# A relational graph network with attention on one Trainium2 core: another order of the steps of a tile, fewer TensorE signals, and a landing wait at each fourth group of gathers

## The chip, the cores and the metric

The kernel runs on 1 core of one Trainium2 chip. The metric is the device time of one execution in microseconds. A core has five engines that run their own instruction streams and meet at semaphores: TensorE (PE), VectorE (DVE), ScalarE (ACT), GpSimd (POOL) and SyncE (SP). Transfers run on 16 DMA engines and are issued here by SyncE, ScalarE and GpSimd.

## The reference

6250 nodes with 256 features, 106250 edges (50000 random pairs both ways, and one loop for each node), sorted by destination. First a relational layer norm block with three graph layers, then an attention block. Cut to what matters:

```python
h = jnp.maximum(_layernorm(x), 0.0)
for l in range(3):                                  # R = 8 relations
    xr = jnp.einsum('nd,rde->rne', h, W_rel[l])      # one table row per node and relation
    msg = xr[edge_type, src]                         # a gather of 1 KB rows
    agg = segment_sum(msg, dst, num_segments=N)
    h = relu(agg + h @ W_root[l] + bias[l])
x = x + h
h = relu(_layernorm(x)) @ Wv + bv
c = leaky_relu((h @ wq + bq)[src] + (h @ wk + bk)[dst])
attn = softmax of c over the edges of one destination
x = x + segment_sum(h[src] * attn, dst)
```

## The kernel before

Nodes are cut into NT = 49 tiles of 128. An opening stage normalises x, and for each tile multiplies by the 8 relation matrices and stores a table with 8 x 256 numbers a node (1 MB a tile) in HBM. Then come three relational passes l = 0, 1, 2 and the attention stage. Loop edges are taken out of the edge list; what is left, sorted by destination, stands in 787 chunks of 128 edges.

**Gathers.** `gather_pass` (L665) runs on GpSimd. It gathers one chunk (128 rows of 1 KB, in attention 1040 B) with one indirect DMA at L676. Four chunks make a group; there are GROUPS = 197 groups and a ring with places for RINGS = 10 groups in SBUF. `landed[n % RINGS]` counts what has landed, `quad_done` what TensorE has summed. From the tenth group on GpSimd waits until the group ten before has been summed (L672) or, in attention, released (L674). In attention (l == L) it also waits, ahead of every second group, until the group before has landed (L669, L670). A pass starts when the tables of the pass before are stored (`wait_tables`, L680).

**One tile of a relational pass.** TensorE sums each chunk into a window of 32 nodes with a 0/1 mask as weights (`sum_windows`, L1745, matmuls at L1755). Two groups make a pair, which ScalarE copies to SBUF (`keep_pairs`, L1496). A tile needs seven groups; mostly two new pairs (four groups) a tile (`new_pairs`, L94; tile 0 four pairs, tile 34 three, tiles 1 and 48 one). `sum_tile` (L1760) adds the groups of tile i with masks into PSUM; VectorE adds the root part to it (`sum_up`, L1231), TensorE turns the result (`turn_sum`, L1773), ScalarE applies relu (`relu_turned`, L1444), and TensorE multiplies by the next weights (`transform`, L1649): four banks of 512 columns for the 8 relations and a fifth, half bank for the root part, with a signal for each. ScalarE copies three banks to `stage` (`keep_bank`, L1505), VectorE the fourth (`evacuate`, L910). VectorE also adds the loop edges bank by bank to `root` (`add_loops`, L932) and the fifth bank (L926). SyncE stores the table of the tile (`store_next`, L835).

**The order, written out by hand.** TensorE per i (L1779): half of the new pairs of tile i, turn of i-1, the other half, transform of i-1, sum of i. VectorE per i (L1247): `sum_up` of i, masks of i+2, in the first pass the loop edges of tile i+1 from the old table (`add_first_loops`, L945), `next_table` of i (which is `evacuate`). ScalarE per i (L1519): the same order as TensorE. SyncE per i (L859): in the first pass the features of i and the old table of i (`load_features`, L818, `load_back`, L824), then the store of i-2. The third pass ends in `to_h` (L1794) instead of `transform`, and stores the smaller h table.

Of the kernel before, what the change touches and what calls it, by code (L numbers as in the profile page):

```python
# [20 lines left out]
def gnn_program(nc, x, src, dst, etype, w_rel, w_root, bias, wv, bv, wq, bq, wk, bk, out):  # L21
# [63 lines left out]
    def pairs_to(t):  # L85
        return (first_quad(t) + SPAN - 1) // PAIR + 1 if t >= 0 else 0
# [5 lines left out]
        return max(t for t in range(NT) if first_quad(t) // PAIR <= p) + 1  # L92

    def new_pairs(t):  # L94
        pairs = range(pairs_to(t - 1), pairs_to(t))
        half = (len(pairs) + 1) // 2
        return pairs[:half], pairs[half:]

    assert WINDOW * GROUP == P and pairs_to(NT - 1) == NP and GROUPS >= SPAN
    assert all(pairs_to(t) - first_quad(t) // PAIR <= SUM_RING for t in range(NT))  # L100
# [33 lines left out]
    with ctx:  # L134
# [343 lines left out]
        def _(pool):  # L478
# [186 lines left out]
            def gather_pass(l, table, width):  # L665
                if l:
                    pool.wait_ge(quad_done, l * GROUPS)
                for n in range(GROUPS):
                    if l == L and n and n % 2 == 0:  # L669
                        pool.wait_ge(landed[(n - 1) % RINGS], 16 * gathers_to(l, n - 1))  # L670
                    if n >= RINGS and l < L:
                        pool.wait_ge(quad_done, l * GROUPS + n - RINGS + 1)  # L672
                    elif n >= RINGS:
                        pool.wait_ge(released, n - RINGS + 1)  # L674
                    for c in chunks_of(n):
                        pool.indirect_dma_start(  # L676
                            slot(c % RING, width), None, table,
                            bass.IndirectOffsetOnAxis(ap=code[:, c:c + 1], axis=0)).then_inc(landed[n % RINGS], 16)
# [203 lines left out]
        def _(dve):  # L882
# [27 lines left out]
            def evacuate(l, i, use, b, first=False, bias_at=False):  # L910
                q = R // 2 - 1
                if not first:
                    add_loops(l, i, use, b, range(0, R - 2))
                dve.wait_ge(transformed[b], CREDIT + NB * use + q + 1)
                dve.wait_ge(stored[b], table_stored(l, b, use))
                nc.vector.tensor_copy(stage[:, b, 512 * q:512 * (q + 1)], bank[q][:, :]).then_inc(evacuated[q], 1)  # L916
                if first:
                    if bias_at:
                        dve.wait_ge(weights_loaded, weights_of(0))
                    nc.vector.tensor_copy(root[:, i, :], bias_row[:, :]).then_inc(evacuated[NB - 1], 1)  # L920
                    return
                add_loops(l, i, use, b, range(R - 2, R))
                dve.wait_ge(transformed[b], CREDIT + NB * use + NB)
                settle(dve, loops_done((l - 1) * NT + i, R))
                dve.wait_ge(root_step, loops_done((l - 1) * NT + i, R))
                nc.vector.tensor_tensor(root[:, i, :], bank[NB - 1][:, 0:D], root[:, i, :], ALU.add  # L926
                                        ).then_inc(evacuated[NB - 1], 1)

            def loop_weight(i, t):
                return loops[:, bass.ds(i, 1), t]  # L930
# [1 line left out]
            def add_loops(l, i, use, b, types):  # L932

                for t in types:
                    if t % 2 == 0 and t // 2 < R // 2 - 1:
                        settle(dve, CREDIT + l * NT + i + 1)
                        dve.wait_ge(evacuated[t // 2], CREDIT + l * NT + i + 1)
                    if t:
                        settle(dve, loops_done((l - 1) * NT + i, t))
                        dve.wait_ge(root_step, loops_done((l - 1) * NT + i, t))  # L940
                    nc.vector.scalar_tensor_tensor(root[:, i, :], bank[t // 2][:, t % 2 * D:(t % 2 + 1) * D], loop_weight(i, t),  # L941
                                                   root[:, i, :] if t else bias_row[:, :], ALU.mult, ALU.add
                                                   ).then_inc(root_step, 1)

            def add_first_loops(i, j, b):  # L945
# [279 lines left out]
            def conv_head(l):  # L1225
                for q in (0, NB - 1):
                    dve.wait_ge(evacuated[q], CREDIT + NT * (l + 1))
                with dve.If(nb > 0):
                    further(dve, lambda k, i: far_conv_block((l * nb + k) * NT + i, k, i))

# [10 lines left out]
            for l in range(L - 1):  # L1241
                conv_head(l)
                first_masks(l)
                dve.wait_ge(weights_loaded, weights_of(l + 1))
                if l == 0:
                    add_first_loops(0, 0, 0)
                for i in range(NT):  # L1247
                    j, b = divmod(i, 2)
                    sum_up(l, i, j, b)
                    upcoming_masks(l, i + 2)  # L1250
                    if l == 0 and i + 1 < NT:
                        add_first_loops(i + 1, (i + 1) // 2, 1 - b)
                    next_table(l, i, j, b)

            conv_head(L - 1)
            first_masks(L - 1)
# [186 lines left out]
        def _(act):  # L1443
# [59 lines left out]
                    nc.scalar.copy(pair_sums(p)[:, 0:width], pair_ps[p % 2][:, 0:width]).then_inc(pair_kept, 1)  # L1503

            def keep_bank(l, use, b, q):  # L1505
                act.wait_ge(transformed[b], CREDIT + NB * use + q + 1)
# [9 lines left out]

            for l in range(L - 1):
                conv_head(l)
                for i in range(NT + 1):  # L1519
                    early, late = new_pairs(i) if i < NT else ((), ())  # L1520
                    keep_pairs(l, early)
# [4 lines left out]
                    keep_pairs(l, late)  # L1526
# [4 lines left out]
            conv_head(L - 1)  # L1531
            for i in range(NT + 1):
                early, late = new_pairs(i) if i < NT else ((), ())
                if i:
                    deviation(NT + i - 1)
                keep_pairs(L - 1, early)
# [3 lines left out]
                keep_pairs(L - 1, late)  # L1540

            def lower_score(c, i, b):
                part = columns(scores[b], c)
# [96 lines left out]
        def _(pe):  # L1640
# [7 lines left out]

            def transform(step, use, b, banks, first=False, lead=False, between=None):  # L1649
                found = None  # L1650
                if banks[0] == 0:
                    pe.wait_ge(xT_ready[b], use + 1)
                for q in banks:
                    pe.wait_ge(evacuated[q], CREDIT + step)
# [5 lines left out]
                    for k in range(K):  # L1660
                        last = nc.tensor.matmul(bank[q][:, 0:width], xT[:, b, k, :],  # L1661
                                                weights[:, k, 512 * q:512 * q + width],
                                                start=(k == 0), stop=(k == K - 1))
                    last.then_inc(transformed[b], 2 if first and q == NB - 2 else 1)
                    if q == 0 and between:
                        found = between()
                return found

            AHEAD = list(range(NB - 2))
            REST = list(range(NB - 2, NB))  # L1670
            FIRST_REST = REST[:-1]

            def tile_before_layers(j, b):
                transform(2 * j + b, j, b, AHEAD, lead=True)
# [70 lines left out]
            def sum_windows(l, pairs):  # L1745
                for p in pairs:
                    if l or p > 1:
                        pe.wait_ge(pair_kept, l * NP + p - 1 if p > 1 else l * NP)
                    for q in range(PAIR * p, min(PAIR * (p + 1), GROUPS)):
# [3 lines left out]
                        for c in chunks_of(q):  # L1753
# [22 lines left out]
            for l in range(L - 1):  # L1776
                far_conv(l)
                pe.wait_ge(weights_loaded, weights_of(l + 1))
                for i in range(NT + 1):  # L1779
                    early, late = new_pairs(i) if i < NT else ((), ())  # L1780
# [5 lines left out]
                    if i:  # L1786
                        transform((l + 1) * NT + i - 1, (l + 1) * USES[b] + j, b, AHEAD + REST)
                    if i < NT:
                        sum_tile(l, i, i // 2, i % 2)

            far_conv(L - 1)
            pe.wait_ge(params_loaded, 16 * (5 + K))

            def to_h(j, b):  # L1794
# [4 lines left out]
                                            start=(k == 0), stop=(k == K - 1))  # L1799
                last.then_inc(h_ready[b], 1)  # L1800

            for i in range(NT + 1):
                early, late = new_pairs(i) if i < NT else ((), ())
                sum_windows(L - 1, early)
                if i:
                    j, b = divmod(i - 1, 2)
                    turn(L * USES[b] + j, b)
                sum_windows(L - 1, late)
                if i:
                    to_h(j, b)  # L1810
                if i < NT:
                    sum_tile(L - 1, i, i // 2, i % 2)

            def turn_scores(b, c):
                for s in slots_of(c):
# [98 lines left out]
```

## Time and profile before

| | us |
|---|---|
| median of 3 runs | 4712.99 (4710.78 to 4715.3) |
| profiled execution | 4720.85 |
| its span, first to last instruction | 4719.1 |
| opening stage, to the first gather | 375.3 |
| relational pass 1, 2, 3, first to last gather | 1017.0, 1005.6, 1008.8 |
| without a gather after pass 1, 2, 3 | 40.3, 36.9, 24.5 |
| attention, first to last gather | 1178.9 |
| after the last gather | 31.9 |

The page gives the busy time of each engine and its share of the span; the chain of work that ended last, followed back from the last instruction; groups of instructions by line; and transfers by line. In a chain "issue" is time in which an engine waited for nothing that the profile shows. The table by stage cuts the span at the first and last gather of each pass.

### The profile page before, as it was taken

How to read it: one execution, taken by the hardware profiler on the slowest of the kernel's cores; microseconds unless marked ns; L12 is line 12 of the kernel's file. 1: busy time of each engine (PE TensorE's matmuls, PEld its weight loads, DVE VectorE, ACT ScalarE, POOL GpSimd, SP SyncE). 2: the span in 40 equal slices, each digit the busy share in tenths (PEclk: the TensorE clock that was granted, in tenths of full speed). 3: DMA queues.
4: the chain of work that ended last, by engine and by line, in shares of the span. 5: the costliest groups of instructions: out<-in, count | busy, mean ns of one | idle time of the engine just before them, and what ended most of it. 6: DMA issues, size and time to landing. Idle time of an engine off the chain costs nothing.

```text
span 4719.1 us, 48875 instructions
## 1 busy us (share of the span) xinstructions
PE 3233.6 (69%) x14171; PEld 1925.4 (41%) x14171; DVE 1885.9 (40%) x4736; ACT 1234.9 (26%) x2949; POOL 3138.4 (67%) x3305
## 2 busy tenths in 40 slices
PE   9997777887785777777774444444436666666666
PEld 4444444443342334333342222222225555555555
DVE  4545555554452333333331222222224444444444
ACT  2231111111111111111110000000016665656565
POOL 1136777777766777777757777777756666666664
PEclk9997888888887888888886666666667887788888
DMA  6545666666654444444443444444433333333332
GB/s 217 184 177 196 202 215 215 206 213 205 201 186 145 156 157 155 149 156 147 156 137 111 116 115 116 117 116 115 116 92 99 101 101 101 101 99 100 100 101 78
DMA packets 239997, 680.99 MB, mean 144 GB/s; under 512 B 60188, under 2 KB 111988, under 8 KB 215028
## 3 DMA queue, kind: packets, MB, share of 16 engines
q0 software_dynamic: 152400, 419.03, 31.2%
q1 hardware_dynamic: 73256, 245.85, 13.9%
q10 hardware_dynamic: 14076, 12.93, 1.0%
q8 instruction: 124, 2.03, 0.2%
q14 instruction: 141, 1.16, 0.1%
HBM read 501.99 MB, written 175.58 MB: 144 GB/s over the span
## 4 chain that ended last, share of the span: by engine, by line
POOL 59%; issue 20%; PE 11%; DMA 8%; DVE 1%; ACT 0%; POOLq 0%; DVEq 0%; SPq 0%; ACTq 0%
POOL ring L676 59%; PE bank L1661 9%; DMA ring<-h_table,code 6%; DMA ring<-table,code 2%; PE both_sums L1769 1%; PE pair_ps L1755 1%; PE turn_root L1646 0%; PE pair_ps L1866 0%; PE turn_root L1661 0%; PE both_sums L1766 0%; DMA table<-stage 0%; DVE stage L916 0%; PE bank L1798 0%; DVE z L907 0%; DVE stats L896 0%
## 5 line engine op out<-in xcount | busy, mean ns | idle before, releaser
L676 POOL DMA_INDIRECT ring<-table,code x2361 | 2312.6, 979 | 840.7 <-issue 750.9
L1661 PE MATMUL bank<-wide,xT 128*128 128x512 f32 x2352 | 1193.7, 665 | 3.6 <-ACT xT L1447 3.6
L1755 PE MATMUL pair_ps<-ring,masks 128*32 128x256 f32 x4722 | 464.8, 487 | 1046.9 <-DMA ring<-table,code 1041.7
L676 POOL DMA_INDIRECT ring<-h_table,code x787 | 749.5, 952 | 453.8 <-issue 233.3
L1661 PEld LDWEIGHTS bank<-wide,xT 128*128 128x128 f32 x2352 | 491.5, 216 | 655.4 <-issue 650.0
L1503 ACT COPY masks<-pair_ps 128x512 f32<-128x512 f32 x297 | 173.5, 584 | 1895.2 <-PE pair_ps L1755 1895.2
L1755 PEld LDWEIGHTS pair_ps<-ring,masks 128*32 128x32 f32 x4722 | 122.6, 120 | 1271.4 <-issue 1193.8
L1866 PE MATMUL pair_ps<-ring,stage 128*128 x1764 | 515.8, 443 | 0.6 <-ACT stage L1583 0.6
L1769 PE MATMUL both_sums<-masks 128*128 128x256 f32 x2058 | 485.8, 389 | 1.6 <-ACT masks L1503 1.6
L1373 DVE TENSOR_SCALAR masks<-masks,ring 128x128 f32<-128x128 f32 x882 | 202.0, 308 | 615.4 <-SPq L805 558.5
L1769 PEld LDWEIGHTS both_sums<-masks 128*128 128x128 f32 x2058 | 411.2, 200 | 66.9 <-issue 3.3
L1866 PEld LDWEIGHTS pair_ps<-ring,stage 128*128 128x128 f32 x1764 | 383.7, 230 | 56.1 <-issue 0.9
L941 DVE SCALAR_TENSOR_TENSOR root<-bank,loops,root 128x256 f32<-128x256 f32 x686 | 331.1, 483 | 168.2 <-ACT stage L1509 125.5
L1816 PE MATMUL bank<-ident,masks 128*128 128x128 f32 x931 | 176.8, 320 | 285.7 <-DVE wide L1308 223.1
L941 DVE SCALAR_TENSOR_TENSOR root<-bank,loops,bias_row 128x256 f32<-128x256 f32 x98 | 47.4, 484 | 746.9 <-ACT stage L1509 746.7
L1509 ACT COPY stage<-bank 128x512 f32<-128x512 f32 x294 | 172.3, 586 | 499.9 <-PE bank L1661 499.9
L1261 DVE TENSOR_TENSOR stage<-both_sums,root 128x256 f32<-128x256 f32 x49 | 20.8, 425 | 674.4 <-PE both_sums L1769 674.4
L1544 ACT ACTIVATE wide<-bank,low_key 128x512 f32<-128x512 f32 (+1 forms) x245 | 162.9, 665 | 459.6 <-PE bank L1816 459.5
L1567 ACT ACTIVATE masks<-node_row,local 128x128 f32<-128x128 f32 x931 | 281.9, 393 | 0.0
L1816 PEld LDWEIGHTS bank<-ident,masks 128*128 128x128 f32 x931 | 125.9, 163 | 349.1 <-issue 337.8
L1822 PE MATMUL bank<-ident,wide 128*128 128x128 f32 x931 | 179.0, 324 | 115.4 <-ACT wide L1577 115.4
L951 DVE SCALAR_TENSOR_TENSOR root<-back,loops,root 128x256 f32<-128x256 f32 x392 | 192.6, 491 | 12.3
(247 smaller groups left out, 2663.9 us busy)
## 6 DMA issues: line engine op xcount, KB each, us to landing
table<-stage SPq DMA_DIRECT2D x144, 1024.0 KB
back<-table SPq DMA_DIRECT2D x49, 1024.0 KB, 7.5
ring<-table,code POOLq DMA_INDIRECT x2361
ring<-h_table,code POOLq DMA_INDIRECT x787
h_table<-stage SPq DMA_DIRECT2D x49, 130.0 KB, 2.6
back<-h_table ACTq DMA_DIRECT2D x49, 130.0 KB
features<-xT SPq DMA_DIRECT2D x49, 128.0 KB, 4.0
first_T<-features SPq DMA_DIRECT2D x49, 128.0 KB, 3.5
```

The lines of the kernel that those rows point to most:

```text
L676: pool.indirect_dma_start(slot(c % RING, width), None, table, bass.IndirectOffsetOnAxis(ap=code[:, c:c + 1], axis=0)).then_inc(landed[n % ...
L941: nc.vector.scalar_tensor_tensor(root[:, i, :], bank[t // 2][:, t % 2 * D:(t % 2 + 1) * D], loop_weight(i, t), root[:, i, :] if t else bia ...
L951: nc.vector.scalar_tensor_tensor(root[:, i, :], back[:, b, t * D:(t + 1) * D], loop_weight(i, t), root[:, i, :], ALU.mult, ALU.add).then_i ...
L1373: last = nc.vector.tensor_scalar(masks[:, b, s, :], masks[:, b, s, :], -FAR, source, ALU.mult, ALU.add)
L1503: nc.scalar.copy(pair_sums(p)[:, 0:width], pair_ps[p % 2][:, 0:width]).then_inc(pair_kept, 1)
L1567: last = nc.scalar.activation(masks[:, b, s, :], node_row[:, :], ACT.Abs, scale=-1.0, bias=local[:, bass.ds(i, 1), s])
L1661: last = nc.tensor.matmul(bank[q][:, 0:width], xT[:, b, k, :], weights[:, k, 512 * q:512 * q + width], start=(k == 0), stop=(k == K - 1))
L1755: last = nc.tensor.matmul(pair_ps[p % 2][at_row:at_row + WINDOW, q % PAIR * D:(q % PAIR + 1) * D], window_masks(k)[:, c % CHUNKS_AT_ONCE, ...
L1769: last = nc.tensor.matmul(sum_ps[b][:, 0:D], masks[:, b, s, :], quad_sums(first_quad(i) + s), start=(s == 0 and l > 0), stop=(s == SPAN - 1))
L1816: last = nc.tensor.transpose(score_ps[c % 2][:, s % GROUP * P:(s % GROUP + 1) * P], masks[:, b, s, :], ident[:, :])
L1822: last = nc.tensor.transpose(attn_ps[c % 2][:, s % GROUP * P:(s % GROUP + 1) * P], scores[b][:, s * P:(s + 1) * P], ident[:, :])
L1866: last = nc.tensor.matmul(pair_ps[b][:, 0:D], attn_slot(s), at_offset(where[0][s]) if s < SLOTS else own_rows[:, b, 0:D], start=(s == 0), ...
```

## The change

The order of the steps of a tile changes in all three passes, on TensorE, VectorE and ScalarE. TensorE: windows of tile 0 ahead of the loop; then per i the turn of i-1, the sum of i, the windows of i+1, the transform of i-1. The transform takes the root half bank first and signals once, behind the last bank, for all five (`ROOT_FIRST`); a pair of groups signals `quad_done` once. The turn waits until the root half bank of the tile before is read. VectorE takes the table of i-1 after the sum of i, and begins it with the root part and the bias. ScalarE follows TensorE. In `gather_pass` a landing wait stands ahead of every fourth group in the relational passes; attention keeps its own at every second.

```diff
     def new_pairs(t):
-        pairs = range(pairs_to(t - 1), pairs_to(t))
-        half = (len(pairs) + 1) // 2
-        return pairs[:half], pairs[half:]
+        return range(pairs_to(t - 1), pairs_to(t))
...
                 for n in range(GROUPS):
-                    if l == L and n and n % 2 == 0:
+                    if n and n % (2 if l == L else 4) == 0:
                         pool.wait_ge(landed[(n - 1) % RINGS], 16 * gathers_to(l, n - 1))
...
                 if not first:
+                    dve.wait_ge(transformed[b], CREDIT + NB * use + 1)
+                    nc.vector.tensor_tensor(root[:, i, :], bank[NB - 1][:, 0:D], bias_row[:, :], ALU.add
+                                            ).then_inc(evacuated[NB - 1], 1)
                     add_loops(l, i, use, b, range(0, R - 2))
-                dve.wait_ge(transformed[b], CREDIT + NB * use + q + 1)
+                dve.wait_ge(transformed[b], CREDIT + NB * use + (q + 1 if first else q + 2))
...
                 add_loops(l, i, use, b, range(R - 2, R))
-                dve.wait_ge(transformed[b], CREDIT + NB * use + NB)
-                settle(dve, loops_done((l - 1) * NT + i, R))
-                dve.wait_ge(root_step, loops_done((l - 1) * NT + i, R))
-                nc.vector.tensor_tensor(root[:, i, :], bank[NB - 1][:, 0:D], root[:, i, :], ALU.add
-                                        ).then_inc(evacuated[NB - 1], 1)
...
                     if l == 0 and i + 1 < NT:
                         add_first_loops(i + 1, (i + 1) // 2, 1 - b)
-                    next_table(l, i, j, b)
+                    if i:
+                        next_table(l, i - 1, (i - 1) // 2, 1 - b)
+                next_table(l, NT - 1, PAIRS, 0)
...
-                    last.then_inc(transformed[b], 2 if first and q == NB - 2 else 1)
+                    if banks != ROOT_FIRST:
+                        last.then_inc(transformed[b], 2 if first and q == NB - 2 else 1)
+                    elif q == banks[-1]:
+                        last.then_inc(transformed[b], NB)
...
+            ROOT_FIRST = [NB - 1, *range(NB - 1)]
...
-                        last.then_inc(quad_done, 1)
+                    last.then_inc(quad_done, min(PAIR * (p + 1), GROUPS) - PAIR * p)
...
+                sum_windows(l, new_pairs(0))
                 for i in range(NT + 1):
-                    early, late = new_pairs(i) if i < NT else ((), ())
-                    sum_windows(l, early)
                     if i:
                         j, b = divmod(i - 1, 2)
+                        pe.wait_ge(evacuated[NB - 1], CREDIT + (l + 1) * NT + i - 1)
                         turn_sum(l, j, b)
-                    sum_windows(l, late)
-                    if i:
-                        transform((l + 1) * NT + i - 1, (l + 1) * USES[b] + j, b, AHEAD + REST)
                     if i < NT:
                         sum_tile(l, i, i // 2, i % 2)
+                    if i + 1 < NT:
+                        sum_windows(l, new_pairs(i + 1))
+                    if i:
+                        transform((l + 1) * NT + i - 1, (l + 1) * USES[b] + j, b, ROOT_FIRST)
...
```

The third pass (L1802) and the loops of ScalarE (L1517, L1532) change in the same way; `keep_bank` waits one count further, and the first step of `add_loops` adds to `root` rather than to the bias.

## Rows read from the trace of the kernel before

**Rows 1.** The page, busy time of each engine, its share of the span, and instructions.

```profile
PE 3233.6 (69%) x14171; PEld 1925.4 (41%) x14171; DVE 1885.9 (40%) x4736; ACT 1234.9 (26%) x2949; POOL 3138.4 (67%) x3305
```

**Rows 2.** The page, the chain that ended last, shares of the span by engine.

```profile
POOL 59%; issue 20%; PE 11%; DMA 8%; DVE 1%; ACT 0%; POOLq 0%; DVEq 0%; SPq 0%; ACTq 0%
```

**Rows 3.** Table by stage: length, then busy us of each engine, clock, DMA.

```profile
375.32:1392.30 1016.98, 786.94 (x3524) 431.87 (x3524) 528.96 (x1094) 151.31 (x282) 777.35 (x787) 0.85 0.63 208
1392.30:1432.62 40.32, 35.42 (x114) 19.31 (x114) 22.88 (x48) 7.00 (x13) 0.00 (x0) 0.96 0.25 99
1432.62:2438.23 1005.61, 742.00 (x3241) 377.80 (x3242) 321.00 (x604) 151.87 (x283) 766.02 (x787) 0.82 0.48 154
...
2475.11:3483.89 1008.78, 457.51 (x2506) 249.72 (x2507) 248.63 (x747) 89.01 (x192) 769.17 (x787) 0.66 0.41 115
...
3508.38:4687.24 1178.86, 788.42 (x3630) 641.85 (x3631) 554.44 (x1689) 703.37 (x1873) 749.52 (x787) 0.81 0.37 100
```

**Rows 4.** Groups by line on POOL: count, busy us, mean ns, idle before, releasers.

```profile
L676 POOL DMA_INDIRECT ring<-table,code x2361 | 2312.6, 979 | 840.7 <-issue 750.9 <-DMA table<-stage 81.6 <-PE pair_ps L1755 8.2
L676 POOL DMA_INDIRECT ring<-h_table,code x787 | 749.5, 952 | 453.8 <-issue 233.3 <-DMA ring<-h_table,code 219.6 <-SPq L816 0.9
```

**Rows 5.** Timeline of the second pass: start us, us, what, [idle before].

```profile
1890.80 0.95 POOL L676 DMA_INDIRECT ring<-table,code  x1 [0.30 <-issue]
...
1893.72 1.08 PE L1755 MATMUL pair_ps<-ring,masks 128*32 128x256 f32 x8 [3.60 <-DMA ring<-table,code]
```

**Rows 6.** Waits of POOL: waited for, us in total, times, longest.

```profile
POOL ring L676 <- DMA ring<-h_table,code: 219.6, 98, 3.2
...
POOL ring L676 <- PE pair_ps L1755: 8.2, 27, 0.3
```

**Rows 7.** Timeline of POOL at the start of attention.

```profile
3517.15 0.95 POOL L676 DMA_INDIRECT ring<-h_table,code  x1 [0.30 <-issue]
3520.14 0.95 POOL L676 DMA_INDIRECT ring<-h_table,code  x1 [2.04 <-DMA ring<-h_table,code]
...
3580.28 0.95 POOL L676 DMA_INDIRECT ring<-h_table,code  x1 [3.17 <-DMA ring<-h_table,code]
```

**Rows 8.** Pieces of the chain that ended last, in order of time.

```profile
1619.13 5.53 DMA ring<-table,code
...
3517.15 2.73 DMA ring<-h_table,code
```

**Rows 9.** Timeline of the first pass, a group's last gather and its matmuls.

```profile
1304.30 0.95 POOL L676 DMA_INDIRECT ring<-table,code  x1 [0.30 <-issue]
...
1311.11 1.08 PE L1755 MATMUL pair_ps<-ring,masks 128*32 128x256 f32 x8 [5.00 <-DMA ring<-table,code]
```

**Rows 10.** Timeline of the first pass, one tile on VectorE and TensorE.

```profile
900.05 4.21 DVE L951 SCALAR_TENSOR_TENSOR root<-back,loops,root 128x256 f32<-128x256 f32 x8
...
908.20 8.88 PE L1661 MATMUL bank<-wide,xT 128*128 128x512 f32 x16
...
917.11 0.69 DVE L916 COPY stage<-bank 128x512 f32<-128x512 f32 x1
...
917.72 1.06 DVE L941 SCALAR_TENSOR_TENSOR root<-bank,loops,root 128x256 f32<-128x256 f32 x2
917.78 1.03 PE L1766 MATMUL both_sums<-first_root,first_T 128*128 128x256 f32 x4
...
918.64 3.19 PE L1769 MATMUL both_sums<-masks 128*128 128x256 f32 x14
```

**Rows 11.** The page, DMA issues: count, KB each, us from issue to landing.

```profile
back<-table SPq DMA_DIRECT2D x49, 1024.0 KB, 7.5
```

**Rows 12.** Timeline between the first and second pass.

```profile
1421.24 7.13 PE L1661 MATMUL bank<-wide,xT 128*128 128x512 f32 x16 [0.47 <-ACT xT L1447]
```

**Rows 13.** Timeline of the second pass, a gather beside VectorE's masks.

```profile
1621.11 1.08 DVE L971 SCALAR_TENSOR_TENSOR masks<-row_node,node_row 128x896 f32<-128x896 f32 x1
1621.63 1.38 POOL L676 DMA_INDIRECT ring<-table,code  x1 [0.30 <-issue]
```

More of the change, by code:

```diff
@@ L937, in add_loops @@
                         dve.wait_ge(evacuated[t // 2], CREDIT + l * NT + i + 1)
-                    if t:
+                    if t == 0:
+                        dve.wait_ge(evacuated[NB - 1], CREDIT + l * NT + i + 1)
+                    else:
                         settle(dve, loops_done((l - 1) * NT + i, t))
@@ L941, in add_loops @@
                     nc.vector.scalar_tensor_tensor(root[:, i, :], bank[t // 2][:, t % 2 * D:(t % 2 + 1) * D], loop_weight(i, t),
-                                                   root[:, i, :] if t else bias_row[:, :], ALU.mult, ALU.add
+                                                   root[:, i, :], ALU.mult, ALU.add
                                                    ).then_inc(root_step, 1)
@@ L1227, in conv_head @@
                     dve.wait_ge(evacuated[q], CREDIT + NT * (l + 1))
+                if l:
+                    dve.wait_ge(root_step, loops_done((l - 1) * NT + NT - 1, R))
                 with dve.If(nb > 0):
@@ L1505, in keep_bank @@
             def keep_bank(l, use, b, q):
-                act.wait_ge(transformed[b], CREDIT + NB * use + q + 1)
+                act.wait_ge(transformed[b], CREDIT + NB * use + q + 2)
                 if q == 0:
@@ L1518, in _ @@
                 conv_head(l)
+                keep_pairs(l, new_pairs(0))
                 for i in range(NT + 1):
-                    early, late = new_pairs(i) if i < NT else ((), ())
-                    keep_pairs(l, early)
                     if i:
@@ L1525, in _ @@
                         relu_turned(use, b, transformed[b], NB * use)
-                    keep_pairs(l, late)
+                    if i + 1 < NT:
+                        keep_pairs(l, new_pairs(i + 1))
                     if i:
@@ L1531, in _ @@
             conv_head(L - 1)
+            keep_pairs(L - 1, new_pairs(0))
             for i in range(NT + 1):
-                early, late = new_pairs(i) if i < NT else ((), ())
-                if i:
-                    deviation(NT + i - 1)
-                keep_pairs(L - 1, early)
                 if i:
@@ L1539, in _ @@
                     relu_turned(L * USES[b] + j, b, h_ready[b], j)
-                keep_pairs(L - 1, late)
+                if i < NT:
+                    deviation(NT + i)
+                if i + 1 < NT:
+                    keep_pairs(L - 1, new_pairs(i + 1))
             def lower_score(c, i, b):
@@ L1650, in transform @@
                 found = None
-                if banks[0] == 0:
+                if banks[0] in (0, NB - 1):
                     pe.wait_ge(xT_ready[b], use + 1)
@@ L1669, in _ @@
             AHEAD = list(range(NB - 2))
-            REST = list(range(NB - 2, NB))
-            FIRST_REST = REST[:-1]
+            FIRST_REST = [NB - 2]
+            ROOT_FIRST = [NB - 1, *range(NB - 1)]
             def tile_before_layers(j, b):
@@ L1778, in _ @@
                 pe.wait_ge(weights_loaded, weights_of(l + 1))
+                sum_windows(l, new_pairs(0))
                 for i in range(NT + 1):
-                    early, late = new_pairs(i) if i < NT else ((), ())
-                    sum_windows(l, early)
                     if i:
                         j, b = divmod(i - 1, 2)
+                        pe.wait_ge(evacuated[NB - 1], CREDIT + (l + 1) * NT + i - 1)
                         turn_sum(l, j, b)
-                    sum_windows(l, late)
-                    if i:
-                        transform((l + 1) * NT + i - 1, (l + 1) * USES[b] + j, b, AHEAD + REST)
                     if i < NT:
                         sum_tile(l, i, i // 2, i % 2)
+                    if i + 1 < NT:
+                        sum_windows(l, new_pairs(i + 1))
+                    if i:
+                        transform((l + 1) * NT + i - 1, (l + 1) * USES[b] + j, b, ROOT_FIRST)
             far_conv(L - 1)
@@ L1800, in to_h @@
                 last.then_inc(h_ready[b], 1)
+            sum_windows(L - 1, new_pairs(0))
             for i in range(NT + 1):
-                early, late = new_pairs(i) if i < NT else ((), ())
-                sum_windows(L - 1, early)
                 if i:
@@ L1807, in _ @@
                     turn(L * USES[b] + j, b)
-                sum_windows(L - 1, late)
+                if i < NT:
+                    sum_tile(L - 1, i, i // 2, i % 2)
+                if i + 1 < NT:
+                    sum_windows(L - 1, new_pairs(i + 1))
                 if i:
                     to_h(j, b)
-                if i < NT:
-                    sum_tile(L - 1, i, i // 2, i % 2)
             def turn_scores(b, c):
```

## Prediction, made before the changed kernel ran

> **What bounds the kernel now.** I read the share of busy time first, then the chain that ended last, then the busy time by stage, and only then single instructions. The busy shares alone settle little: TensorE 69%, GpSimd 67% [rows 1]. The chain settles it: GpSimd's gathers at L676 hold 59% of the span and a further 20% is "issue", GpSimd between two gathers; TensorE holds 11% [rows 2]. The table by stage shows where. Each of the three relational passes is one unbroken run of 787 gathers (1016.98, 1005.61 and 1008.78 us), and between two passes stands a stretch without any gather, 40.32 us in the first case [rows 3]. A gather in such a pass takes 979 ns on average [rows 4] and the next starts 0.30 us after its end [rows 5]: 787 x (0.979 + 0.30) = 1007 us, the length of a pass. So in the passes GpSimd never waits for anything that matters (its waits for TensorE's release of a ring place come to 8.2 us in all, 0.3 at most [rows 6]); TensorE, VectorE and ScalarE follow the data and have slack: TensorE is busy 787, 742 and 458 us of about 1010.
>
> The attention stage (1178.86 us for the same 787 gathers [rows 3]) is the reader's key to this change, for there GpSimd already waits for a landing ahead of every second ring group. Its gathers are a little shorter, 952 ns [rows 4], and yet the stage is 170 us longer. The rows show why: the eighth gather starts at 3517.15, and the next not at 3518.40 but at 3520.14, after 2.04 us of idleness in place of 0.30; a later one shows 3.17 [rows 7]. Such waits come to 219.6 us over 98 times [rows 6].
>
> **The change, part by part.**
>
> *Landing waits.* With GROUPS = 197, n = 4, 8, ..., 196 gives 49 waits a pass, 147 in three passes. Each comes straight ahead of a gather, names the group whose last gather was issued just before, and so can be passed only when that gather has landed. GpSimd executes in order: what is queued behind the wait is the next 16 gathers, and behind those the window sums of TensorE, so the whole pass. Cost of one: the landing, 2.73 us from the start of the gather [rows 8], plus the 0.26 to the next start (3520.14 - 3517.15 = 2.99), less the 1.25 that one gather takes anyway: 1.74 us [rows 7]. Over the 98 waits of attention the mean is 219.6 / 98 - 0.30 = 1.94 [rows 6]. That the same holds in a relational pass is seen where TensorE stands waiting for a group in the second one: its last gather starts at 1890.80 and the matmul on it at 1893.72, 2.92 later [rows 5].
>
> *By pass.* Third pass: only small transfers beside the gathers, as in attention: 49 x 1.95 = 96 us. Second pass: a 1 MB table store each tile. A gather started just behind one lands in 5.53 us [rows 8], which would make a wait 4.54. When do they meet? Four groups are a tile's share of gathers, so the wait falls at a fixed place of TensorE's tile: for tiles up to 34 after the second of the four groups, later after the last (one tile takes three pairs there). In the first case the transform starts some 13 us after GpSimd's restart and ends at 22; the store goes out 4 to 5 us after that, early in the next round, and is over when the wait comes at 19. In the second the store goes out at about 14, close to the wait. I take the quiet row for 34 waits (1.82) and 2.3 for 15: 98 us, 2.0 each; bounds 1.74 and 4.54. First pass: besides the store it loads 1 MB of the old table back per tile. Beside this a group's last gather started at 1304.30 reaches TensorE only at 1311.11, 6.81 later [rows 9], so a wait may cost from 1.74 to 5.7 (6.81 - 1.1, as 2.92 stands to the 1.82 used below). By the same timing most of this traffic is over before the wait, but it lasts longer; I take 2.9, nearer to the quiet end: 142 us. Sum: 96 + 98 + 142 = 336 us. All waits at the quiet price give 147 x 1.74 = 256; the busy price throughout the first pass alone would add (5.7 - 2.9) x 49 = 137.
>
> Of the landing the Trainium skill, "DMA: Bandwidth & Descriptors", section "Anatomy of one DMA — SWDGE (gpsimd) path", gives a fit of about 2.0 us plus bytes over 436e3: for the 128 KB of a gather some 2.3 us, an estimate by that page. By it a wait would be 0.43 us cheaper and the sum 63 us smaller; the measured 2.73 [rows 8] decides, and I keep the row.
>
> *New order on TensorE.* Turn of i-1, sum of i, windows of i+1, transform of i-1, in place of windows, turn, windows, transform, sum. The amount of work is the same. It lies beside the gathers: one tile of the first pass needs 8.88 us for the transform's four banks and some 1 for its fifth, 3.19 + 1.03 for the sum with its root part [rows 10], at most 4 x 1.08 for four groups of windows [rows 5] and some 1 for the turn, 19.4 us together, while 16 gathers take 20.5 and a wait on top. Price within a pass: nothing, cover 1 us a tile and the wait. Were that cover gone, every us would cost 49 a pass.
>
> *Five signals a tile.* The transform now signals once, after its fifth bank, and each pair of groups once. The four table copies so start after the transform rather than within it, and the last waits on VectorE for the root addition and six loop steps (0.53 us each) and takes 0.69 itself, 4.4 us in all [rows 10]. A ring place is released up to one group (5 us) later; GpSimd runs ten groups (50 us) ahead at most. Inside a pass both are covered; the ends of signals themselves are below what a row shows, 0 to 1 us a tile, all beside the gathers.
>
> *VectorE.* It now takes table i-1 after the sum of i, and in the first pass after the 8 first-step sums of i+1. That moves the store of a table, and the SyncE queue is in order: behind the store wait the load of the features and the load back, which the next first-step sums need. So in the first pass a new loop is closed: first-step sums 4.21, root addition, six steps and copy 4.4 [rows 10], SyncE's three issues some 1.1, load back 7.5 [rows 11]: 17 us a tile, under the 20.5 of the gathers. The 7.5 was measured with 4 us between store and load back; issued at once behind it perhaps 10, so 20. Covered, but thinly.
>
> *Between passes* nothing is covered. Behind the last landing there now remain three transforms where two to three stood: one takes 8.88 [rows 10] while the clock is partly down, the last before the boundary took 7.13 [rows 12]. One more transform and the late copy (8.88 + 4.4, so +13, the changed gaps between sums about cancelling), less the three gathers that now come after the last wait (-3.8): +9 at each of two table boundaries. Ahead of attention the step behind the landing is the short one to h, and the sum comes sooner: -3. Together +15; bounds 0 and +25.
>
> *Gathers.* Mask steps on VectorE lengthen some gathers: one that starts while L971 runs takes 1.38 instead of 0.95 us [rows 13]. Against attention's mean this is 2361 x (979 - 952 ns) = 64 us in all [rows 4]. If the masks fell into GpSimd's new waits, this much would come back; by my timing they fall some 5 us after a restart, so I count 0, bound -64. The Trainium skill, "SBUF — State Buffer", in its diagram notes on the two sides, calls the pair of ports shared by VectorE and GpSimd an exclusive lock. The row agrees.
>
> Sum: 336 + 15 = 351 us. On the profiled execution, 4720.85 us, that gives 5072; this execution stood 7.9 us above the median of the three runs, so 5064 on the median's scale.
>
> **The rivals.**
> (a) The first pass binds elsewhere: the loop of store, load back and first-step sums, or landings at the busy price. With 14 us for the load back a tile takes 24.1 where the gathers with a wait take 23.4: +35 us; with landings at 6.81 throughout +137. Together or in part: about 5100 to 5200. For it: the thin cover. Against: the load back's 7.5.
> (b) Cheaper waits: all quiet (256) and the 64 us of long gathers half hidden: 4713 + 256 + 10 - 32 = about 4947 to 4990. For it: a pausing GpSimd leaves the queues emptier. Against: attention pauses more often and still shows 1.94.
> (c) The other side, faster: the wait finds its group landed already, because GpSimd stands there for a ring place anyway, and the masks run in these pauses. The place is the release wait right behind the new one. Price then: +15 - 64, so about 4664; it decides for faster where a wait costs less than (64 - 15) / 147 = 0.33 us. Against it: release waits of 0.3 us at most [rows 6].
> (d) The waits don't bite, because the count asked for has long been reached. Then only the boundaries show: 4728, slower by 0.3%, or about no change with some of the 64 us. The count is that of all gathers of that ring place up to the group just issued, so I see no room for it.
>
> **How the numbers follow.** Forecast 0.73, (a) 0.12, (b) 0.10, (c) 0.03, (d) 0.02. The forecast's own spread, from the bounds of landing and boundaries, is about 5000 to 5130; with parts of (a) and (b) the range for 8 in 10 is 4950 to 5180. About 0.2% (9 us) is what a measurement of this kernel can tell from no change. Slower 0.95, faster 0.03, same 0.02.
>
> **What would show it.** In the profile after: 147 idle gaps of about 2.0 to 2.3 us ahead of L676 in the passes, ended by the landing of ring, summing to about 336 + 147 x 0.3 = 380 us; passes of about 1159, 1104 and 1105 us; a first boundary of 49 us; the first 375 us and the attention stage as they were. Wrong, if the gaps are absent or TensorE's release or the load back ends them (a, c), or if gaps in the first pass are as short as in the third.

## The result, and the profile after

The changed kernel takes 5053.13 us, median of 8 runs (5045.71 to 5056.68), against 4716.68 us of the kernel before in the same measurement (8 runs, 4709.85 to 4723.89): a ratio of 1.0712, 95% interval 1.07 to 1.0723. It is slower by 336 us; 5064 had been forecast.

The table by stage of the changed kernel, cut at the first and last gather of each pass as in [rows 3] (length, then busy us of PE, PEld, DVE, ACT and POOL, granted clock, DMA share, GB/s):

```profile
375.81:1529.40 1153.59, 797.59 (x3516) 452.43 (x3517) 521.19 (x1088) 141.94 (x279) 776.24 (x787) 0.83 0.55 182
1529.40:1585.58 56.18, 41.48 (x124) 22.43 (x122) 25.72 (x53) 7.59 (x16) 0.01 (x1) 0.93 0.27 99
1585.58:2680.61 1095.03, 739.57 (x3224) 385.05 (x3225) 309.07 (x594) 141.07 (x279) 766.14 (x787) 0.83 0.44 140
2680.61:2729.46 48.85, 38.00 (x115) 19.57 (x114) 22.06 (x45) 7.49 (x16) 0.00 (x1) 0.95 0.23 90
2729.46:3819.04 1089.58, 471.74 (x2505) 276.07 (x2506) 248.03 (x740) 88.81 (x192) 761.31 (x787) 0.65 0.37 107
3819.04:3842.77 23.73, 12.30 (x50) 8.49 (x49) 10.63 (x44) 9.18 (x27) 0.00 (x1) 0.79 0.12 35
3842.77:5024.28 1181.51, 783.38 (x3626) 638.17 (x3627) 555.22 (x1689) 701.81 (x1872) 747.31 (x787) 0.82 0.37 100
```

Compare with [rows 3], and with the lengths in the table of the profile before. The passes have grown from 1016.98, 1005.61 and 1008.78 us to 1153.59, 1095.03 and 1089.58: +136.6, +89.4 and +80.8, together 306.8. The stretches without a gather grew from 40.3, 36.9 and 24.5 to 56.18, 48.85 and 23.73: +27.1. Attention stands at 1181.51 against 1178.86. With these 2.7 us, 0.5 more in the opening and 1.2 less behind the last gather, that is the whole difference of the two spans, 5054.9 - 4719.1 = 335.8 us. TensorE's busy time in a pass hardly moved, nor did GpSimd's (776 us against 777 in the first pass): work was not added, the passes were stretched.

What stretched them stands in the groups and the waits of GpSimd (now at L674), which answer to [rows 4] and [rows 6]. First the groups by line, then who GpSimd waited for (us in total, times, longest):

```profile
L674 POOL DMA_INDIRECT ring<-table,code x2361 | 2303.7, 976 | 1183.8 <-issue 720.8 <-DMA ring<-table,code 359.8 <-DMA table<-stage 100.5
L674 POOL DMA_INDIRECT ring<-h_table,code x787 | 747.3, 950 | 457.9 <-issue 231.5 <-DMA ring<-h_table,code 224.6 <-SPq L814 1.8
```

```profile
POOL ring L674 <- DMA ring<-table,code: 359.8, 147, 7.4
POOL ring L674 <- DMA ring<-h_table,code: 224.6, 98, 4.1
```

147 waits for the landing of a gather have come in, 359.8 us; less the 0.30 that stood between two gathers anyway, 359.8 - 147 x 0.30 = 316 us, of which the passes show 307, as the gathers themselves took 9 us less (2312.6 - 2303.7). Attention's 98 waits are as they were.

The single gaps show two prices. One wait in the middle of the first pass and one near its end, timeline of the changed kernel (start, us, what, idle time before and what ended it):

```profile
903.42 0.93 SPq L825 DMA_DIRECT2D back<-table  x1
...
913.07 4.13 DVE L949 SCALAR_TENSOR_TENSOR root<-back,loops,root 128x256 f32<-128x256 f32 x8 [7.66 <-DMA back<-table]
...
916.40 1.10 POOL L674 DMA_INDIRECT ring<-table,code  x1 [2.03 <-DMA ring<-table,code]
```

```profile
1411.88 1.03 SPq L825 DMA_DIRECT2D back<-table  x1
...
1420.62 4.15 DVE L949 SCALAR_TENSOR_TENSOR root<-back,loops,root 128x256 f32<-128x256 f32 x8 [6.80 <-DMA back<-table]
...
1421.04 0.94 POOL L674 DMA_INDIRECT ring<-table,code  x1 [5.15 <-DMA ring<-table,code]
```

At 916.40 the gap is 2.03 us, the same as in attention [rows 7]: the load back issued at 903.42 had arrived at 913.07, when VectorE begins on it, before the last gather of the group had even started (913.41). At 1421.04 the gap is 5.15: here the load was issued at 1411.88 and arrives at 1420.62, almost at the same time as the group. Over the first pass the 49 landing gaps split cleanly: the first 36 have a mean of 2.17 us (1.99 to 3.44), the last 13 one of 5.64 (4.41 to 7.37). At all 13 the load back was issued 2.4 to 3.8 us ahead of the group's last gather, and GpSimd started again 0.4 to 0.9 us after VectorE had begun on the loaded rows. The three longest of the 36 (3.44, 2.80 and 2.67) are those where the load arrived 1.4 to 3.0 us after that last gather had started. In the second pass the two means are 2.07 and 2.31, in the third 2.14 and 2.06.

Between the first and second pass the chain that ended last shows what lengthened the stretch (start, us, what; the longer pieces of it):

```profile
1518.81 6.65 DMA ring<-table,code
...
1528.68 7.49 PE bank L1663 x16
...
1540.27 0.69 DVE stage L917
1541.88 7.61 DMA back<-table
...
1560.77 6.88 PE bank L1663 x16
...
1570.71 6.88 PE bank L1663 x16
...
1581.68 0.69 DVE stage L917
1582.39 2.33 DMA table<-stage
```

The last group with a wait behind it lands at 1525.5. Behind it stand four transforms (the prediction counted three): tile 45's (1528.68), 46's (not on the chain), 47's (1560.77) and 48's (1570.71, the counterpart of [rows 12]); in the old order the first transform behind this landing was that of tile 46, so there is one more, as the prediction had it. Two things more are on the chain: the copy of the fourth bank (1540.27), 4 us after its transform ended, and the load back of the last tile (1541.88), which SyncE could issue only behind the store that waited for that copy. The load back's time from issue to landing has become (page, DMA issues; [rows 11] before):

```profile
back<-table SPq DMA_DIRECT2D x49, 1024.0 KB, 8.9
```

### The profile page after: what moved, and what is told of

The parts are those of the page before. It is cut to its first block, busy times and chain, and to the rows that moved or that the text cites. A ratio compares the mean times of both kernels' runs of the same rounds, so it can differ in the third digit from the quotient of the medians.

```text
span 5054.9 us, 49161 instructions
## 1 busy us (share of the span) xinstructions
PE 3262.8 (65%) x14171; PEld 1981.4 (39%) x14171; DVE 1876.6 (37%) x4736; ACT 1215.4 (24%) x2949; POOL 3126.8 (62%) x3305
## 4 chain that ended last, share of the span: by engine, by line
POOL 52%; issue 19%; DMA 16%; PE 10%; DVE 2%; ACT 0%; POOLq 0%; SPq 0%; DVEq 0%; ACTq 0%
POOL ring L674 52%; DMA ring<-table,code 10%; PE bank L1663 8%; DMA ring<-h_table,code 6%; PE both_sums L1774 1%; DMA back<-table 1%; PE turn_root L1663 0%; PE turn_root L1648 0%; PE pair_ps L1760 0%; DVE root L939 0%; DVE root L949 0%; PE pair_ps L1872 0%; DVE stage L917 0%; DMA table<-stage 0%; PE both_sums L1771 0%
## 5 line engine op out<-in xcount | busy, mean ns | idle before, releaser
L674 POOL DMA_INDIRECT ring<-table,code x2361 | 2303.7, 976 | 1183.8 <-issue 720.8
L1760 PE MATMUL pair_ps<-ring,masks 128*32 128x256 f32 x4722 | 442.2, 473 | 1260.8 <-DMA ring<-table,code 1233.9
L1663 PE MATMUL bank<-wide,xT 128*128 128x512 f32 x2352 | 1111.7, 627 | 0.5 <-ACT xT L1449 0.5
L674 POOL DMA_INDIRECT ring<-h_table,code x787 | 747.3, 950 | 457.9 <-issue 231.5
L1774 PE MATMUL both_sums<-masks 128*128 128x256 f32 x2058 | 531.3, 415 | 2.2 <-ACT masks L1505 2.2
L1774 PEld LDWEIGHTS both_sums<-masks 128*128 128x128 f32 x2058 | 434.5, 216 | 71.7 <-issue 4.4
L939 DVE SCALAR_TENSOR_TENSOR root<-bank,loops,root 128x256 f32<-128x256 f32 x784 | 378.4, 483 | 90.2 <-ACT stage L1511 19.3
L912 DVE TENSOR_TENSOR root<-turn_root,bias_row 128x256 f32<-128x256 f32 x98 | 41.6, 425 | 963.7 <-PE bank L1663 963.3
L1511 ACT COPY stage<-bank 128x512 f32<-128x512 f32 x294 | 153.3, 594 | 874.5 <-PE bank L1663 874.5
L1282 DVE TENSOR_TENSOR stage<-bank,bv_row 128x256 f32<-128x256 f32 x49 | 20.8, 425 | 632.7 <-PE bank L1804 632.7
```

Source lines behind the costliest of these rows:

```text
L674: pool.indirect_dma_start(slot(c % RING, width), None, table, bass.IndirectOffsetOnAxis(ap=code[:, c:c + 1], axis=0)).then_inc(landed[n % ...
L1774: last = nc.tensor.matmul(sum_ps[b][:, 0:D], masks[:, b, s, :], quad_sums(first_quad(i) + s), start=(s == 0 and l > 0), stop=(s == SPAN - 1))
```

## The experiments

**Order and signals without the waits.**

```diff
-                    if n and n % (2 if l == L else 4) == 0:
+                    if l == L and n and n % 2 == 0:
```

> The changed kernel without the 147 landing waits of the relational passes; its order of steps and its signals stay. Theory (the waits on GpSimd are the cost, order and signals cost only between the passes): the passes fall back to about 1017, 1006 and 1009 us, the stretches without a gather stay some 30 us longer in sum than before, so about 4748 us against 4717 before. Rival (the order with its load back behind the store binds the first pass): the first pass stays 30 to 60 us longer than before, 4780 to 4810 us.

Measured: 4747.86 us, ratio to the kernel before 1.0067 (1.0055 to 1.0079). Table by stage, the three passes and the stretch behind each:

```profile
374.98:1390.97 1015.99, 773.42 (x3502) 451.54 (x3502) 518.12 (x1080) 142.89 (x278) 776.39 (x787) 0.85 0.62 206
1390.97:1453.92 62.95, 46.24 (x136) 25.40 (x136) 29.91 (x61) 8.17 (x17) 0.00 (x0) 0.88 0.26 95
1453.92:2456.99 1003.07, 714.16 (x3214) 380.22 (x3218) 308.32 (x594) 140.46 (x278) 763.42 (x787) 0.86 0.48 153
2456.99:2509.26 52.27, 41.73 (x128) 21.85 (x128) 21.73 (x45) 8.08 (x17) 0.00 (x0) 0.93 0.22 84
2509.26:3515.00 1005.74, 473.39 (x2500) 279.30 (x2501) 247.56 (x739) 88.87 (x191) 766.17 (x787) 0.66 0.40 115
3515.00:3541.04 26.04, 14.58 (x56) 10.27 (x54) 11.05 (x45) 9.20 (x27) 0.00 (x1) 0.76 0.11 33
```

Each pass is as long as before, to about 3 us; so the thin cover of the load back in the first pass holds, and order and signals cost nothing inside a pass. The stretches between are 22.7, 15.4 and 1.5 us longer than in the kernel before. So the waits carry some nine tenths of the change, 5053 - 4748 = 305 us, and the rest lies between the passes.

**The waits in the old order.** The kernel before with only this line of the change:

```diff
-                    if l == L and n and n % 2 == 0:
+                    if n and n % (2 if l == L else 4) == 0:
```

> The kernel before with the landing wait ahead of each fourth group in the relational passes and nothing else of the change. Theory: 147 gaps of 2.0 us and more ahead of gathers, third pass about 1090 to 1095, second about 1095 to 1105, first 1110 to 1160 according to where store and load back fall; stretches between passes as before; 5000 to 5050 us. Rival (the order or the signals of the change make the time): 4720 to 4760 us.

Measured: 4982.61 us, ratio 1.0573 (1.0557 to 1.0588). The three passes, and the wait:

```profile
376.03:1491.43 1115.40, 811.23 (x3535) 439.90 (x3536) 530.14 (x1098) 151.76 (x283) 771.45 (x787) 0.82 0.57 190
1528.36:2619.03 1090.67, 750.28 (x3243) 379.62 (x3244) 321.08 (x604) 151.75 (x283) 765.24 (x787) 0.79 0.44 142
2653.93:3746.90 1092.97, 482.35 (x2510) 277.80 (x2511) 246.04 (x747) 85.90 (x192) 767.55 (x787) 0.65 0.37 106
```

```profile
POOL ring L676 <- DMA ring<-table,code: 320.0, 147, 3.7
```

The second and third pass grow by 85.1 and 84.2 us, about as in the changed kernel (89.4 and 80.8). The first grows by 98.4 instead of 136.6: its first 36 gaps have a mean of 2.11 us, its last 13 one of 3.24, not 5.64. The total is below the 5000 to 5050 us that were expected. The waits alone make most of the loss in either order, and the order decides how dear the late ones in the first pass are.

**The waits two groups later.** To see whether the long gaps belong to the end of the pass or to a place in the tile:

```diff
-                    if n and n % (2 if l == L else 4) == 0:
+                    if n and (n % 2 == 0 if l == L else n % 4 == 2):
```

> The changed kernel with its waits two groups later (n = 2, 6, 10 ... instead of 4, 8, 12 ...), still 49 a pass. Theory (the long gaps at the end of the first pass come from the place of the wait in the tile, where store and load back run): the first some 35 waits of the first pass now take about 5.5 us and the last 13 about 2.1, the pass grows by 60 to 90 us, the second by 0 to 15: 5115 to 5155 us. Rival (the long gaps belong to the end of the pass, whatever the place): the last 13 gaps stay long, 5050 to 5060 us.

Measured: 5130.62 us, ratio 1.0886 (1.0869 to 1.0904). The passes, then two early waits of the first pass and a late one, timeline of GpSimd:

```profile
376.67:1596.49 1219.82, 800.00 (x3502) 447.63 (x3502) 516.53 (x1080) 140.67 (x278) 776.23 (x787) 0.82 0.52 171
1657.50:2754.83 1097.33, 735.46 (x3219) 382.99 (x3220) 308.67 (x594) 140.74 (x279) 763.88 (x787) 0.83 0.44 140
2807.09:3898.14 1091.05, 464.68 (x2500) 266.92 (x2501) 250.20 (x739) 88.70 (x191) 765.30 (x787) 0.65 0.37 106
```

```profile
513.51 1.07 POOL L674 DMA_INDIRECT ring<-table,code  x1 [6.17 <-DMA ring<-table,code]
...
538.02 1.00 POOL L674 DMA_INDIRECT ring<-table,code  x1 [4.35 <-DMA ring<-table,code]
```

```profile
1537.25 0.94 POOL L674 DMA_INDIRECT ring<-table,code  x1 [2.13 <-DMA ring<-table,code]
```

The picture has turned over: the first 36 gaps of the first pass now have a mean of 5.27 us, the last 13 one of 2.26, and the pass is 66 us longer than with the waits at n = 4, 8, .... So the price of a wait is set by its place in the tile and not by its place in the pass.

**The load back made small.** From the third tile on the first pass loads 256 numbers a node instead of 2048. This leaves out the old rows of seven of the eight relations, whose loop edges are then added from stale data:

```diff
-                sp.dma_start(back[:, b, :], tables_by_node[0][i * P:(i + 1) * P, :]).then_inc(back_loaded[b], 16)
+                width = TW if i < 2 else D
+                sp.dma_start(back[:, b, 0:width], tables_by_node[0][i * P:(i + 1) * P, 0:width]).then_inc(back_loaded[b], 16)
```

> The changed kernel with its waits, but from the third tile on the first pass loads back 128 KB of a tile's old table in place of 1 MB, so that the loop edges of the other seven relations are added from stale rows. Theory (the load back is what delays the landing at the last 13 waits of the first pass): these gaps fall from about 5.5 to 2.1 to 3.5 us, the others stay, the first boundary loses some 6 us: 5005 to 5030 us against 5053. Rival (the store of the table does it): gaps of 5 us stay, 5040 to 5055 us.

Measured: 5015.53 us, ratio 1.0625 (1.0609 to 1.0641). GpSimd's landing waits in the passes:

```profile
POOL ring L674 <- DMA ring<-table,code: 321.5, 147, 3.4
```

38 us less than in the changed kernel (359.8), all of it in the first pass: the last 13 gaps fall to a mean of 2.98 us, the first 36 stay quiet, at 2.07. The load back delays these landings; what is left above 2.1 is about 0.9 us. Whether the store of the table, still in place, makes this rest, no run tested.

**Waiting for an older group.**

```diff
-                        pool.wait_ge(landed[(n - 1) % RINGS], 16 * gathers_to(l, n - 1))
+                        back_by = 1 if l == L else 2
+                        pool.wait_ge(landed[(n - back_by) % RINGS], 16 * gathers_to(l, n - back_by))
```

> The changed kernel with each relational wait naming the group before the one just issued (n-2 instead of n-1); attention's waits unchanged. That group's last gather started 6.3 us before the next gather is due, and a quiet landing takes 2.7 to 2.9. Theory (a wait costs the landing that is left over): gaps vanish but for some of 0.5 to 1 us beside the load back, time within 0 to 20 us of the kernel without waits. Rival (a wait costs by itself, for instance because GpSimd is held up or the queue starts anew): still 100 us or more above it.

Measured: 4761.18 us, ratio 1.01 (1.0086 to 1.0115). GpSimd's waits:

```profile
POOL ring L675 <- DMA ring<-h_table,code: 219.4, 98, 3.7
...
POOL ring L675 <- DMA ring<-table,code: 18.8, 14, 2.1
```

All 147 waits are still in the program, yet only 14 show as a wait for a landing, 18.8 us; the kernel is 13 us above the one without waits, and 18.8 - 14 x 0.30 = 14.6 us of landing account for that. A wait costs what is left of the landing when GpSimd comes to it, and nothing of its own that this measurement can tell.

**Signals bank by bank.** On top of the kernel without relational waits:

```diff
-                    if banks != ROOT_FIRST:
-                        last.then_inc(transformed[b], 2 if first and q == NB - 2 else 1)
-                    elif q == banks[-1]:
-                        last.then_inc(transformed[b], NB)
+                    last.then_inc(transformed[b], 2 if first and q == NB - 2 else 1)
```

> The kernel without relational landing waits (no_waits), but the transform signals after each of its five banks again. Theory (the late single signal costs some 4 us behind the last transform of the first two passes, and once more behind the store that holds up the load back at the end of the first): stretches without a gather of about 55 and 48 us where no_waits had 63.0 and 52.3, passes unchanged, 4733 to 4742 us where no_waits took 4748. Rival (the longer stretches come from the order alone): 4748 us.

Measured: 4734.86 us, ratio 1.0031 (1.002 to 1.0041). The two stretches between the relational passes:

```profile
1391.37:1442.09 50.72, 42.84 (x136) 23.43 (x136) 29.93 (x61) 9.15 (x17) 0.00 (x1) 0.95 0.34 134
...
2448.48:2492.53 44.05, 39.63 (x119) 21.27 (x118) 22.04 (x45) 8.56 (x16) 0.00 (x1) 0.96 0.25 99
```

They are 12.2 and 8.2 us shorter than with the single signal (62.95 and 52.27). Of the extra length over the kernel before (22.7 and 15.4) this is over half; 10.4 and 7.2 remain with the order. Where the 8.2 us of the second stretch come from is seen in the two chains (start, us, what). First the end of that stretch with the single signal, then bank by bank:

```profile
2484.46 6.88 PE bank L1663 x16
...
2493.27 1.13 PE turn_root L1663 x4
2494.40 6.88 PE bank L1663 x16
...
2505.38 0.69 DVE stage L917
```

```profile
2473.03 6.87 PE bank L1663 x16
...
2480.58 1.13 PE turn_root L1663 x4
2481.72 6.88 PE bank L1663 x16
...
2488.62 0.70 DVE stage L917
```

Behind the last transform the copy of the fourth bank now starts 4.1 us after TensorE's end (2505.38 against 2494.40 + 6.88) instead of at once. Between the last two transforms 3.1 us pass instead of 1.8, as ScalarE's relu of the next tile stands behind its three copies, which start only after the transform: 1.2 more. At each of the two gaps before, 0.7 more, together 1.4: the turn waits until VectorE has read the root half bank, and this read too starts only after the whole transform. The other 1.4 us lie ahead of the first of the four transforms, where in this execution the landing came later. At the first stretch the late copy and the relu cost the same 4.1 and 1.2 again. There the load back of the last tile is also issued 3.5 us later behind the last gather, as the store ahead of it on SyncE waits for a late copy, and takes 0.6 us longer; and behind it turn, root part and sum of that tile take 7.1 us instead of 4.3, at a granted clock of 0.60 against 1.00 in these stretches, TensorE having stood idle for 4.7 us before them against 1.5. These parts add up to the 12.2; each is read from one execution.

**Attention's own waits.** The prediction took the price of a wait from attention. These waits can be tried themselves, in the kernel before: once naming the group before the last one, once without the wait.

```diff
-                        pool.wait_ge(landed[(n - 1) % RINGS], 16 * gathers_to(l, n - 1))
+                        pool.wait_ge(landed[(n - 2) % RINGS], 16 * gathers_to(l, n - 2))
```

> The kernel before with the 98 landing waits of attention naming the group before the one just issued. Theory (these waits alone make GpSimd's 1179 us there): gaps vanish and the stage falls towards 787 x 1.25 = 985 us, 4525 to 4570 us in all. Rival (another chain takes over, ring places are released too late): GpSimd waits for releases instead, 4600 to 4715 us.

```diff
-                    if l == L and n and n % 2 == 0:
+                    if False:
```

> The kernel before without the 98 landing waits of attention. Both theories as for attention_older, and the same time within 10 us; if it is slower than attention_older by more, the waits were worth something by themselves.

Measured: 4543.09 us, ratio 0.9624 (0.9609 to 0.9638), and 4540.6 us, ratio 0.9622 (0.9607 to 0.9637). For the first, GpSimd's waits for the release of a ring place; for the second, the attention stage:

```profile
POOL ring L676 <- SPq L816: 18.9, 38, 1.1
```

```profile
3506.80:4500.16 993.36, 742.06 (x3603) 619.21 (x3604) 557.54 (x1688) 693.77 (x1867) 751.47 (x787) 0.84 0.44 119
```

The stage falls from 1178.86 to 993.36 us, 787 gathers at 1.26; release waits stay small (18.9 us in 38 times with the older group). In the kernel before these 98 waits were on the chain at nearly their full price: the stage loses 185.5 us, and the waits held 219.6 - 98 x 0.30 = 190. Without them the kernel is faster than both versions, by 3.8% and by 10%.

## Why the prediction held, and where not

*What bounds the kernel.* Right: GpSimd's gathers run without a break in the passes, and every us put between them is a us of the pass. The kernel with older waits and the one without waits show both sides of it.

*The price of a wait.* Right in kind and size. A quiet wait was put at 1.74 to 1.94 us beyond the gap of 0.30; the 49 of the third pass have a mean gap of 2.12 us (103.8 in all), 1.82 beyond it. The row of attention was the right yardstick. By the fit in the Trainium skill, "DMA: Bandwidth & Descriptors", "Anatomy of one DMA — SWDGE (gpsimd) path", a wait would have been 0.43 us cheaper; the quiet gaps do not bear that out: their mean is 2.07 us in the second pass, as attention's 2.04 [rows 7], where 0.43 less would be 1.6.

*By pass.* First pass +136.6 where 142 was forecast, second +89.4 for 98, third +80.8 for 96: 307 for 336. In the first pass the mixture was right by its mechanism: 36 quiet waits and 13 at 5.64, and moving the wait by two groups turned it over. The 2.9 us of the forecast was a choice between two bounds, though; that it came out near the measured mean (3.09 - 0.30 = 2.79) is partly luck. In the second the late waits cost only 0.2 us more than the quiet ones, where 0.5 had been taken for the store; in the third the gathers also became shorter (769.17 to 761.31 us busy), which had been counted at nothing. [Rows 13] show a gather 0.43 us longer beside VectorE's mask step; that this comes from a lock, no run here tested. Two sums slipped: 34 x 1.82 + 15 x 2.3 is 96, not 98, and a load back of 14 us makes 23.7 us a tile by the terms given, not 24.1, so that the +35 of rival (a) would be about +15.

*The step that failed: between the passes.* The prediction put "+9 at each of two table boundaries" and "-3" ahead of attention, together 15. Measured: +15.9, +12.0 and -0.8, together 27. Each +9 was 8.88 for one more transform, 4.4 for the late copy and -3.8 for the gathers behind the last wait. Measured are 10.4 and 7.2 for the order, 12.2 and 8.2 for the single signal, -6.8 and -3.4 for the waits (the changed kernel against the one without them). The late copy itself was right, 4.1 us. What failed is "the changed gaps between sums about cancelling", a term put at nothing: with one signal behind the last bank the next turn and the next relu start later too, 2.7 us at the second boundary. At the first the late copy counts a second time, since the load back that the next sums need waits on SyncE behind the store of an earlier tile, and TensorE's work behind that stop runs at the lower granted clock (0.60 against 1.00). The loop of store and load back had been priced, but only inside the pass.

*The thin cover of the load back* held inside the pass: the first pass is 1016 us without waits. The load itself came in slower, 8.9 instead of 7.5 us, where 10 had been allowed for.

*Two errors* of opposite sign, -29 us in the passes and +12 between them, partly cancel. So the total (5064 for 5053) is nearer than its terms, and that part of it is luck.

## What to carry to other kernels

A wait for the landing of the transfer just issued costs its issuing engine what is left of the landing, here 1.8 us beyond the usual gap in quiet and about 5 beside a 1 MB load; where that engine is the chain, count the waits and multiply. The same wait on a group one older cost 13 us in place of 305, so a bound on what is in flight need not cost much. And where a yardstick for a cost is found in the profile, ask at once whether it is itself a cost that can go: here taking out attention's own waits made the kernel before 181 us faster.

## What the runs showed of the hardware beyond that

The landing of a 128 KB gather was not slowed by a transfer that had just ended, but by one in flight at the same moment. In the first pass the gap was 2.2 us where the 1 MB load back was over or nearly so, 5.6 where it was still under way, and 3.0 at these same waits where it was cut to 128 KB. In attention the release of ring places kept up with GpSimd at its full rate: 4.1 us of release waits without landing waits, with ScalarE busy 694 of 993 us and TensorE 742.
